# Softmax totals from matmuls with ones, and three single maximum banks in place of two double ones

### What is the reference?

```python
q = jnp.einsum('bnsd,neod->bneso', sx, wq)
k = jnp.einsum('bnsd,nod->bnso', sx, wk)
v = jnp.einsum('bnsd,nod->bnso', sx, wv)
scores = jnp.einsum('bnesd,bntd->bnest', q, k) * d ** 0.5 + causal
att = jax.nn.softmax(scores, axis=-1)
qkv = jnp.einsum('bnest,bntd->bnesd', att, v)
...
gs = jax.nn.softmax(jnp.einsum('bnsf,nef->bnse', out, gate_w) + gate_b[None, :, None, :], axis=-1)
mixed = jnp.einsum('bnsed,bnse->bnsd', out.reshape(b, nh, s, ne, d), gs)
```

### What was edited?

The totals no longer come from ScalarE. Beside each group of value matmuls a group of "den" matmuls multiplies the same probabilities by a 128x32 tile of ones into a bank of its own, PVD. ScalarE copies PVD out once a job, and the "lg" stage picks one row of it per expert with a second small matmul. The maximum pass is cut into units of at most 512 columns with three single banks in turn, freed by VectorE; where a row has more than 512 keys its two partial maxima go to a tile of parts, and VectorE joins them once a job. The diagonal masks of several experts in one bank are added by one matmul in place of one each. Planned times are adjusted, and the reads that empty a G bank are placed in the queues no later than just before the third next use of the three banks.

```diff
     def max_units(f):
         units = []
         for i in range(BLOCKS[f][1], BLOCKS[f][2]):
-            cols = P * (i + 1)
-            seg = next(s for s in (128, 256, 512, 1024) if cols <= s)
-            k = min(NE, 1024 // seg)
-            units += [(i, e, k, cols, seg) for e in range(0, NE, k)]
+            for c0 in range(0, P * (i + 1), 512):
+                cols = min(512, P * (i + 1) - c0)
+                seg = next(s for s in (128, 256, 512) if cols <= s)
+                k = 512 // seg
+                units += [(i, e, k, c0, cols, seg) for e in range(0, NE, k)]
         return units
...
                 at(t, "max", max_from[j] + u)
-                at(t + 1.6, "total", max_from[j] + u)
+            at(start[j] - 4.8, "join", j)
...
                 at(t + 1.7, "pv", g)
+                at(t + 3.3, "den", g)
...
+    for (kind, k), again in zip(G_USES, G_USES[BANKS:]):
+
+        tau, i = when[again]
+        for d, name in enumerate(EMPTIED[kind]):
+            when[name, k] = min(when[name, k], (tau, i - 0.6 + 0.1 * d))
+    ORDER = sorted(when, key=when.get)
...
-        MX = [ctx.enter_context(nc.psum_tensor(f"MX{i}", [P, 1024], F32)) for i in range(2)]
+        MX = [ctx.enter_context(nc.psum_tensor(f"MX{i}", [P, 512], F32)) for i in range(3)]
         PVO = ctx.enter_context(nc.psum_tensor("PVO", [P, 512], F32))
+        PVD = ctx.enter_context(nc.psum_tensor("PVD", [P, 512], F32))
...
-                elif kind == "total":
-                    j, i, e0, ne, n_cols, seg = MAXU[k]
-                    t = i - BLOCKS[JOBS[j][0]][1]
-                    act.wait_ge(mx_dve, k + 1)
-                    if k == max_from[j] and j >= 3:
-                        act.wait_ge(gate_dve, gate_at(j - 3, "rd"))
-                    for e in range(e0, e0 + ne):
-                        base = seg * (e - e0)
-                        last = act.activation(MX[k % 2][:, base:base + n_cols],
-                                              MX[k % 2][:, base:base + n_cols], ACT.Exp,
-                                              bias=mx[j % 2][:, e, t:t + 1].bitcast(F32),
-                                              accum_out=den[j % 3][:, t, e:e + 1])
-                    last.then_inc(den_act, 1)
+                elif kind == "out_d":
+                    w = width(JOBS[k][0])
+                    act.wait_ge(pv_pe, group_from[k + 1])
+                    wait(act, lg_pe, k)
+                    act.activation(den_t[:, 0:w], PVD[:, 0:w], ACT.Copy).then_inc(den_act, 1)
...
-                    wait(pe, den_act, k - 1)
-                    ps = MX[k % 2]
+                    wait(pe, mx_dve, k - 2)
+                    ps = MX[k % 3]
+                    diag = c0 + w == P * (i + 1)
                     for e in range(e0, e0 + ne):
                         base = seg * (e - e0)
-                        for c in range(0, n_cols, 512):
-                            w = min(512, n_cols - c)
-                            diag = c + w == n_cols
-                            m = mm(ps[:, base + c:base + c + w], q_st[j % 3][0:96, e, t * P:(t + 1) * P],
-                                   k_st[0:96, n, c:c + w], start=True, stop=not diag)
-                        m = mm(ps[:, base + n_cols - P:base + n_cols], identb[:, :], mask_qk[:, :],
-                               start=False, stop=True)
+                        m = mm(ps[:, base:base + w], q_st[j % 3][0:96, e, t * P:(t + 1) * P],
+                               k_st[0:96, n, c0:c0 + w], start=base == 0, stop=not diag and e == e0 + ne - 1)
+                    if diag:
+                        m = mm(ps[:, :].rearrange("p (e c) -> p e c", c=seg)[:, 0:ne, w - P:w], identb[:, :],
+                               mask_qk[:, 0:ne, :], start=False, stop=True)
...
+                elif kind == "den":
+                    j, kt, off, w, _, ends = GROUPS[k]
+                    if kt == 0:
+                        wait(pe, den_act, j)
+                    for u in range(unit_from[k], unit_from[k + 1]):
+                        for i in range(EXPU[u][2]):
+                            e = EXPU[u][1] + i
+                            m = mm(PVD[D * e:D * e + D, off:off + w], ones_den[:, :],
+                                   probs[u % NP][:, w * i:w * (i + 1)], start=kt == 0, stop=ends)
                     m.then_inc(pv_pe, 1)
-                    pv_open = not ends
...
                     pe.wait_ge(ot_dve, k + 1)
+                    pe.wait_ge(den_act, k + 1)
                     for t in range(width(f) // P):
                         c = slice(t * P, (t + 1) * P)
-                        m = mm(ps[:, t * LG:(t + 1) * LG], o_t[:, c], w_gx[:, n, :], start=True, stop=True)
+                        mm(ps[:, t * LG:t * LG + NE * NE], o_t[:, c], w_gx[:, n, :], start=True, stop=True)
+                        m = mm(ps[:, t * LG + NE * NE:(t + 1) * LG], den_t[:, c], pick[:, :], start=True, stop=True)
...
-                    src = MX[k % 2][:, 0:ne * seg].rearrange("p (e c) -> p e c", c=seg)[:, :, 0:n_cols]
-                    dve.tensor_reduce(mx[j % 2][:, e0:e0 + ne, t], src, AX.X, ALU.max, negate=True).then_inc(mx_dve, 1)
+                    to_mx = mx[j % 2] if i < 4 else mx_part[j % 2][:, c0 // 512, :, :]
+                    dve.tensor_reduce(to_mx[:, e0:e0 + ne, t],
+                                      MX[k % 3][:, :].rearrange("p (e c) -> p e c", c=seg)[:, 0:ne, 0:w],
+                                      AX.X, ALU.max, negate=True).then_inc(mx_dve, 1)
+                elif kind == "join":
+                    b, lo, hi = BLOCKS[JOBS[k][0]]
+                    if hi > 4:
+                        ts = slice(max(0, 4 - lo), hi - lo)
+                        dve.wait_ge(mx_dve, max_from[k + 1])
+                        dve.tensor_tensor(mx[k % 2][:, :, ts], mx_part[k % 2][:, 0, :, ts], mx_part[k % 2][:, 1, :, ts],
+                                          ALU.min).then_inc(mx_joined, 1)
```

More of the change, by code:

```diff
@@ L90, in build @@
         at(gathered(g - 1), "gather", g)
-        for s in range(AGG):
-            at(gathered(g) + 3 + 0.7 * s, "agg", g, s)
+        for s, d in enumerate((3, 5.5, 7.2, 8.4, 9.4)):
+            at(gathered(g) + d, "agg", g, s)
     for b in range(B):
@@ L100, in build @@
     for f, (b, lo, hi) in enumerate(BLOCKS):
-        a = gathered(T * b + hi - 1) + 7
+        a = gathered(T * b + hi - 1) + 10.5
         for d, name in ((-12, "row_load"), (-6, "xn_t"), (-5.6, "xn_c"), (0.3, "agg_t"), (0.8, "agg_c"), (2, "gnn"),
@@ L110, in build @@
             q = max(ready[f] + 2 * n, start.get(j - 2, 0) + 2)
-            for d, name in ((0, "q"), (0.3, "q_hi"), (0.6, "q_lo"), (2, "q_store"), (5, "qk_load")):
+            for d, name in ((0, "q"), (0.5, "q_hi"), (2, "q_lo"), (3, "q_store"), (6, "qk_load")):
                 at(q + d, name, j)
             units = MAXU[max_from[j]:max_from[j + 1]]
-            begin = max(q + 9, start.get(j - 1, 0) + 1)
-            need = sum(k * cols * 0.00125 + 0.3 for _, _, _, k, cols, _ in units)
+            begin = max(q + 10, start.get(j - 1, 0) + 1)
+            need = sum(k * cols * 0.00125 + 0.3 for _, _, _, k, _, cols, _ in units)
             start[j] = max(end.get(j - 1, 0), begin + need + 5)
@@ L131, in build @@
                 at(t + 1.7, "pv", g)
+                at(t + 3.3, "den", g)
             end[j] = t
-            for d, name in ((3, "out_o"), (4.5, "lg"), (5.1, "gate1"), (7.7, "gate_ex"),
-                            (9, "gate2"), (10.8, "gr_t"), (11.3, "gr_c"), (13, "gt"), (13.5, "og"),
-                            (15.5, "mix"), (16, "mix_c")):
+            for d, name in ((4, "out_d"), (4, "out_o"), (6.3, "lg"), (6.9, "gate1"), (9.5, "gate_ex"),
+                            (10.8, "gate2"), (12.6, "gr_t"), (13.1, "gr_c"), (14.8, "gt"), (16.3, "og"),
+                            (18.3, "mix"), (18.8, "mix_c")):
                 at(t + d, name, j)
-        at(end[NH * f + NH - 1] + 18, "mix_store", f)
+        at(end[NH * f + NH - 1] + 21, "mix_store", f)
     TAIL = (("t_load", -4), ("t_yc", 0), ("t_a1", 0.6), ("t_v1", 3.5), ("t_a2", 4.1), ("t_d1", 7),
@@ L146, in build @@
         need_res = [r for r in RES_BLOCKS if BLOCKS[r][1] < BLOCKS[f][2] and BLOCKS[f][1] < BLOCKS[r][2]]
-        t0 = max(t0 + 42, end[NH * f + NH - 1] + 24, max(ready[r] for r in need_res) + 10)
+        t0 = max(t0 + 42, end[NH * f + NH - 1] + 27, max(ready[r] for r in need_res) + 10)
         for name, d in TAIL:
             at(t0 + d, name, f)
-    ORDER = [stage for _, _, stage in sorted(TIMES)]
     BANKS = 3
-    G_KINDS = ("score", "xn_t", "agg_t", "gnn", "xn2_t", "sx", "v", "q", "row_t", "lg", "gr_t", "gt", "mix",
-               "t_yc", "t_v1", "t_h1", "t_h2", "t_zc", "t_v2", "t_lg", "t_rw")
-    G_USES = [s for s in ORDER if s[0] in G_KINDS]
-    G_AT = {s: k for k, s in enumerate(G_USES)}
+    EMPTIED = {"score": (), "xn_t": ("xn_c",), "agg_t": ("agg_c",), "gnn": ("x2",), "xn2_t": ("xn2_c",),
```

(82 more changed lines are left out.)

### What does the profiler show before the change?

How to read it: one execution, slowest core, us unless ns; L and a number is a source line. 1 busy time by engine, 2 the same in 40 slices (tenths; PEclk the granted TensorE clock), 3 DMA queues, 4 the chain that set the end, 5 groups by cost and what they waited for, 6 DMA issues and landing times.

```text
span 2954.9 us, 36863 instructions
## 1 busy us (share of the span) xinstructions
PE 2275.5 (77%) x11766; PEld 1231.6 (42%) x11766; DVE 1928.2 (65%) x3186; ACT 1724.0 (58%) x4070; POOL 1596.9 (54%) x1630
## 2 busy tenths in 40 slices
PE   0025747888888888888878978888788888888886
PEld 0013424444444544454444544444344544445442
DVE  6987658775877577766767667875655455544451
ACT  0003427765667556665766656766567656765683
POOL 6773377765676647564646535666477645640000
PEclk9999757877788768886898878988788877988797
DMA  4446355566465545564554534555345545452110
GB/s 98 96 105 131 71 131 118 105 139 120 87 130 126 119 106 113 117 131 101 122 106 98 134 97 107 116 125 128 81 85 115 124 94 104 89 118 67 39 30 17
DMA packets 203218, 305.99 MB, mean 104 GB/s; under 512 B 44593, under 2 KB 103410, under 8 KB 203026
## 3 DMA queue, kind: packets, MB, share of 16 engines
q1 hardware_dynamic: 151826, 198.68, 23.5%
q0 software_dynamic: 51200, 104.96, 23.4%
HBM read 239.47 MB, written 62.95 MB: 102 GB/s over the span
## 4 chain that ended last, share of the span: by engine, by line
PE 51%; DVE 21%; ACT 13%; issue 10%; DMA 3%; SPq 1%; DVEq 0%; ACTq 0%
PE PVO L789 10%; PE MX L751 8%; PE G L774 8%; ACT MX L605 7%; DVE mx L972 6%; DVE top L918 4%; DVE fetched L930 3%; PE G L812 3%; DVE score L920 3%; PE PVO L768 3%; ACT probs L595 2%; PE G L818 2%; PE G L737 2%; PE G L799 2%; DMA q_st<-mrow 2%
## 5 line engine op out<-in xcount | busy, mean ns | idle before, releaser
L492 POOL DMA_INDIRECT fetched<-table,index x1600 | 1587.2, 992 | 1032.0 <-issue 472.8
L972 DVE TENSOR_REDUCE mx<-MX 128x1 fp32r<-128x640 f32 (+6 forms) x704 | 720.0, 1026 | 552.3 <-PE MX L753 549.9
L595 ACT ACTIVATE probs<-G 128x512 f32<-128x512 f32 (+1 forms) x1216 | 684.0, 579 | 528.9 <-PE G L777 367.0
L605 ACT ACTIVATE MX<-MX,mx 128x128 f32<-128x128 f32 (+7 forms) x1024 | 734.6, 721 | 159.3 <-DVE mx L972 156.7
L774 PE MATMUL G<-q_st,k_st 97*128 97x512 f32 (+3 forms) x1536 | 686.0, 480 | 80.5 <-DMA q_st<-mrow 29.7
L751 PE MATMUL MX<-k_st,q_st 96*128 96x512 f32 (+3 forms) x1536 | 580.3, 460 | 166.5 <-ACT MX L605 129.3
L751 PEld LDWEIGHTS MX<-k_st,q_st 96*128 96x128 f32 x1536 | 322.6, 233 | 328.8 <-ACT MX L605 215.1
L774 PEld LDWEIGHTS G<-q_st,k_st 97*128 97x128 f32 x1536 | 345.4, 227 | 175.1 <-DMA q_st<-mrow 44.4
L789 PE MATMUL PVO<-probs,v_sb 128*32 128x512 f32 (+3 forms) x3072 | 413.2, 607 | 0.8 <-ACT probs L595 0.6
L918 DVE MAX8 top<-score 128x8 f32<-128x1024 f32 x256 | 312.3, 1220 | 2.4
L768 PE MATMUL PVO<-still 128*128 128x256 bf16 x942 | 277.7, 295 | 0.0
(11 more groups left out here) (145 smaller groups left out, 2079.9 us busy)
## 6 DMA issues: line engine op xcount, KB each, us to landing
q_st<-q_cols SPq DMA_DIRECT2D x192, 256.0 KB
adj_t<-in_adj SPq DMA_DIRECT2D x64, 512.0 KB, 3.9
q_cols<-q_hl SPq DMA_DIRECT2D x64, 512.0 KB, 3.6
fetched<-table,index POOLq DMA_INDIRECT x1600
rep<-sx_cols SPq DMA_DIRECT2D x256, 64.0 KB
k_st<-sx_cols SPq DMA_DIRECT2D x192, 64.0 KB
sx_cols<-sx_hl SPq DMA_DIRECT2D x16, 512.0 KB, 4.6
xa<-in_x SPq DMA_DIRECT2D x8, 512.0 KB, 9.3
```

The lines of the kernel that those rows point to most:

```text
L492: pool.indirect_dma_start(fetched[k % 2][:, r, :], None, table[k // T][:, :], bass.IndirectOffsetOnAxis(ap=index[:, k % IDX, r:r + 1], axi ...
L595: act.activation(probs[k % NP][:, 0:ne * w], gbank("score", k)[:, 0:ne * w], ACT.Exp)\
L605: last = act.activation(MX[k % 2][:, base:base + n_cols], MX[k % 2][:, base:base + n_cols], ACT.Exp, bias=mx[j % 2][:, e, t:t + 1].bitcast ...
L972: dve.tensor_reduce(mx[j % 2][:, e0:e0 + ne, t], src, AX.X, ALU.max, negate=True).then_inc(mx_dve, 1)
```

### What were the times without the change?

| what | value |
|---|---|
| time, median of three runs | 2981.69 us (2971.03 to 2987.48) |
| the profiled execution's own time, and its span | 2956.67 us, 2954.9 us |
| mean granted TensorE clock | 0.822 of full speed |
| busy: TensorE, VectorE, ScalarE, GpSimd | 2275.5, 1928.2, 1724.0, 1596.9 us |

### Did it help?

The kernel now needs 5.7% more time.

The changed kernel takes 3146.64 us (median of four runs, 3133.95 to 3168.23) against 2976.51 us before, timed beside it: 1.0574 of the time before, 95% interval 1.0527 to 1.0620. It is slower by 5.7%, about 171 us. The profiled execution of the kernel before (2956.67 us, clock 0.822) was 20 to 25 us faster than its timed runs' median, most of which show a clock of 0.810 to 0.820; so spans of traces set the changed kernels further from it than the ratios do.

A forecast was written before the change was run, and what follows sets the result against it. No engine was taken as full; the chain that ended last was 51% TensorE. 285 + 25 - 207 - 60 - 80 = -37 us, and some 20 us more saved: 2982 - 57 = 2925 us, 8 in 10 between 2770 and 3090 us.

The forecast's parts named there:

- ScalarE pass over the maximum banks taken out: On ScalarE: removing its pass over the maximum banks saves 207 us of chain and 60 us of queueing behind it.
- maximum pass in units of 512, three banks, join: On VectorE: 512 more reductions at roughly 0.15 us fixed cost, 77 us, of which a third, 25 us, counts.
- ones matmuls, selection matmuls and merged masks, the clock's gain taken off: On TensorE: about 433 us more work, 285 us of it on the chain, less about 80 us for a higher clock.
- G banks emptied earlier: In the engine queues: emptying these banks earlier saves some 20 us.
- The ones matmuls and the clock: On TensorE: 413.2 us of added matmuls; mean clock near 0.85 instead of 0.82, worth about 80 us.
- Selection: On TensorE: matmuls like the gate's that pick the totals, adding up to 84.1 us of work.
- Merged masks: On TensorE: 640 of 2048 instructions saved, an estimated 64 us at 0.1 us each.
- The other side: TensorE already the pacemaker: all 433 us count, waits and clock return 250 us, 3165 us; slower was given 0.34.

### Why was the prediction wrong?

The forecast was a gain of 57 us, 2925 us; the kernel lost 171 us. Leaving out the ScalarE pass gave 151 us, and what took its place cost more than twice that. The main cause is the cut of the maximum pass from 704 to 1216 units: in a kernel without the ScalarE pass it raised the time from 2826.5 to 2966.4 us and so used up nearly all of that gain. The ones matmuls and the selection then stand as a plain loss. By the ratios of the runs, each times the 2981.7 us of before (their intervals are mostly some 15 us to either side), beside what was forecast:

| step | forecast, us | measured, us |
|---|---|---|
| ScalarE pass over the maximum banks taken out | -267 | -151 |
| maximum pass in units of 512, three banks, join | +25 | +139 |
| ones matmuls, selection matmuls and merged masks, the clock's gain taken off | +205 | +191: ones 114, selection 77; masks not measured alone |
| G banks emptied earlier | -20 | -3 (interval -10 to +5) |
| sum | -57 | +176; measured in all: +171 |

Two terms were mis-sized by about the same amount, the units by 114 us and the ScalarE pass by 116 us. The merged masks, ScalarE's copy of the ones bank and the other moved planned times have no run of their own; that the parts sum to the whole says only that together these three are small or cancel.

- *The units: a step that failed, too small by more than a factor of five.* The forecast priced 512 more reductions at 0.15 us of VectorE each, counted a third, and put TensorE's side of the cut at nothing. VectorE's part was near: the reductions grew by 58 us of busy time, and with the reductions alone split, even finer than in the change, the time rose by 47 us. The other 92 us or so came with TensorE's smaller units. With them, and the same 1536 maximum matmuls, these read 700.0 in place of 562.2 us of busy time, and the clock fell from 0.832 to 0.806; with only the reductions split they read 571.5 us. A fourth bank left the time where it was, within the noise (2956.1 against 2966.4 us), so a lack of room is not the main reason.
- *How the smaller units cost that much* is settled in part only. The traces show that 512 of the 1536 maximum matmuls started right behind another one with the large units, and 96 with the small ones. At a granted clock of 1.00 one of 256 columns took 278 ns behind another maximum matmul and 373 to 375 ns behind other work, whichever the units. For 416 matmuls, 95 ns each make some 40 us, an estimate. The Trainium skill, TensorE: Matmul & The Clock Gate, section A second HAM failure mode: psum-queue depth-cycling, tells of short pauses of TensorE between groups of matmuls that make its clock go back and forth. The traces agree in the clock, 0.832 to 0.806, but TensorE's idle time did not grow, 630 and 629 us. If all of TensorE's 2193.8 us scaled with the clock, this fall would make 71 of the 114 us of busy time that were added; this is an estimate. Whether the hand-overs or the new order of the matmuls in TensorE's list lower the clock wasn't tried apart. In the changed kernel 418 maximum matmuls start right behind another one, since one mask matmul there follows several of them; so the units may cost less there than the 139 us.
- *The ScalarE pass: right in sign, too large, the other step that failed.* The forecast took its whole 7% of the chain, 207 us, and 60 us for shorter queues. Leaving out the pass alone gave 151 us, with what the clock gained in it: VectorE's share of the chain rose from 21% to 34% in its place. The share of the chain was more than its removal gave, since other queues closed in behind it.
- *The ones matmuls and the clock: near in sum.* Their busy time is 351.2 us, but zeros in their place cost 105 us in the kernel before and 114 us without the ScalarE pass. The forecast's two thirds on the chain, less 80 us for a higher clock, comes to that once selection is added. The clock rose from 0.822 to 0.853 with the zeros, and the time in which TensorE did other work became 49 us shorter. That the sum came out is in part luck, as it also holds a saving for the masks that no run shows.
- *Selection is dear for its size.* It adds 512 instructions of 4 columns, and costs 77 us of the 87 us of busy time that it adds; two thirds of what the 3072 ones matmuls cost.
- *Merged masks* were to save 64 us of TensorE's work, 0.1 us for each of 640 instructions. They were not tried alone, and the sum of the parts, 5 us above the whole, leaves little room for a saving of that size unless the other untried parts cost as much.
- *The other side* named 3165 us, close to what was measured, but by all 433 us of TensorE's work counting. That isn't the reason: zeros with 357.5 us of busy time cost 105 us. The nearness is luck.

### What carries over to other kernels?

Price both sides of a finer cut, and not only columns and the added instructions: it cost 139 us here, 0.27 us for each new unit, while the busy time of the reductions grew by 58 us only. Look at which matmuls no longer follow each other. Take a wait's share of the chain as a bound and not as the gain, and ask which queue closes in: 207 us of the chain stood for 151 us here. Price added TensorE work by what it does to the clock and to idle time as well as by its busy time: 357.5 us of dense matmuls cost 105 us, 87 us of tiny ones 77 us. Don't add the busy times of lines whose matmuls alternate; they overlap.

### What was not expected of the hardware?

- Added matmuls made TensorE's other work faster: with 357.5 us of zero matmuls beside the value matmuls, the time in which TensorE did other work fell from 2275.5 to 2226.9 us, at a mean granted clock of 0.853 in place of 0.822.
- Taking matmuls away gave little back: with most ones matmuls left out of the changed kernel, 274 us of their busy time, some 68 us returned, with the clock down from 0.851 to 0.816.
- A matmul's length depends on what went just before it: at a granted clock of 1.00 a maximum matmul of 256 columns took 278 ns behind another of its kind and 373 ns behind other work, in the kernel without the ScalarE pass. Why is not shown.
- Tiny matmuls aren't cheap: the gate's matmuls of 16 columns and those of 4 columns that select the totals, each with its own 128x128 weights, went by at 170 ns each (87.0 us for 512, 174.2 us for 1024).
- A reduction out of a maximum bank has a fixed cost: 512 more of them, with the same columns in all, took 58.4 us more, 114 ns each. The Trainium skill, Vector Engine (DVE) Microarchitecture Reference, section Measured stream behaviour on trn2, paragraph Rate slope and fixed cost, gives about 75 ns an instruction for built-in one- and two-source operations; the measurement here, of reductions with their source in PSUM, is half as much again.
